# A GRU with an int8 layer behind it: inverse scales through a DRAM row instead of a TensorE transposition, and single transfers for h and the biases

**Trace summary.** One profiled execution on the slowest core, in us unless ns is written; L12 is line 12 of the kernel. 1 busy time (PEld: TensorE's weight loads), 2 busy tenths in 40 slices (PEclk: granted clock), 3 DMA queues, 4 the chain that ended last, 5 costly groups with the idle time before them and its releaser, 6 DMA issues.

```text
span 661.8 us, 10610 instructions
## 1 busy us (share of the span) xinstructions
PE 647.1 (98%) x3423; PEld 365.4 (55%) x3454; DVE 507.4 (77%) x1107; ACT 150.1 (23%) x334; POOL 301.5 (46%) x367
## 2 busy tenths in 40 slices
PE   8998999999999999999999999999999999999996
PEld 4654555655655655555655655655555655655543
DVE  6778778787787787778787787787778787786676
ACT  6413212121121312213121121312213121111111
POOL 1774435543544635435543544635435543532224
PEclk9999999999999999999999999999999999999999
DMA  9920111021111102111021111102011021121111
GB/s 285 324 67 0 33 33 49 17 63 32 32 48 47 48 16 62 33 32 48 16 63 32 32 48 47 48 16 63 32 32 48 16 63 32 33 64 33 33 32 49
DMA packets 21424, 34.69 MB, mean 52 GB/s; under 512 B 3232, under 2 KB 6688, under 8 KB 21408
## 3 DMA queue, kind: packets, MB, share of 16 engines
q1 hardware_dynamic: 21248, 34.29, 18.2%
q10 hardware_dynamic: 160, 0.20, 0.1%
HBM read 26.08 MB, written 8.39 MB: 52 GB/s over the span
## 4 chain that ended last, share of the span: by engine, by line
PE 91%; DVE 3%; POOL 2%; issue 1%; DMA 1%; SPq 1%; ACT 1%; DVEq 0%; POOLq 0%
PE ps_rz L914 34%; PE ps_gi_rz L1017 20%; PE ps_n L921 16%; PE ps_gi_n L1017 9%; PE ps_ffn L938 4%; PE ps_gi_d L1017 3%; PE ps_hT L901 2%; PE ps_gi_rz L893 2%; PE ps_hT L930 1%; DMA wih<-W_ih 1%; PE ps_gi_n L893 1%; PE ps_gi_rz L945 1%; DVE gi L589 1%; SPq L278 1%; DVE wih_lo L574 0%
## 5 line engine op out<-in xcount | busy, mean ns | idle before, releaser
L914 PE MATMUL ps_rz<-whh,hT 128*64 128x512 f32 x1024 | 233.9, 599 | 0.0
L439 POOL TENSOR_TENSOR zh<-rz,h 128x256 f32<-128x256 f32 x64 | 46.8, 731 | 313.5 <-ACT rz L526 313.5
L914 PEld LDWEIGHTS ps_rz<-whh,hT 128*64 128x64 f32 x1024 | 67.8, 136 | 133.1 <-issue 110.1
L921 PE MATMUL ps_n<-whh,hT 128*64 128x256 f32 x1024 | 121.4, 379 | 0.0
L921 PEld LDWEIGHTS ps_n<-whh,hT 128*64 128x64 f32 x1024 | 73.5, 137 | 64.3 <-issue 36.6
L526 ACT ACTIVATE rz<-ps_rz 128x512 f32<-128x512 f32 x64 | 38.2, 597 | 249.4 <-DVE ps_rz L822 249.4
L822 DVE TENSOR_TENSOR ps_rz<-ps_rz,gi 128x512 f32<-128x512 f32 x64 | 44.8, 699 | 46.5 <-PE ps_rz L914 46.5
L488 ACT ACTIVATE hT<-ps_hT 128x256 f32<-128x256 f32 x64 | 24.6, 384 | 122.7 <-PE ps_hT L901 122.7
L1017 PE MATMUL ps_gi_rz<-wih_hi,x_hi 128*128 128x512 f32 x112 | 49.9, 446 | 0.0
L532 ACT ACTIVATE ps_n<-ps_n 128x256 f32<-128x256 f32 x64 | 23.6, 368 | 112.2 <-DVE ps_n L840 112.2
L363 POOL TENSOR_TENSOR x_lo<-x_raw,x_hi 128x512 fp32r<-128x512 f32 x31 | 40.0, 1290 | 11.4 <-ACT x_hi L477 11.4
(11 more groups left out here) (165 smaller groups left out, 1089.1 us busy)
## 6 DMA issues: line engine op xcount, KB each, us to landing
x_raw<-x_cols SPq DMA_DIRECT2D x31, 256.0 KB, 2.6
x_tok<-x SPq DMA_DIRECT2D x62, 128.0 KB, 2.6
out<-y_tok SPq DMA_DIRECT2D x61, 128.0 KB, 2.3
wih<-W_ih SPq DMA_DIRECT2D x12, 256.0 KB, 4.9
whh<-W_hh SPq DMA_DIRECT2D x4, 512.0 KB, 7.9
whh<-W_hh SPq DMA_DIRECT2D x4, 256.0 KB, 9.7
wih<-b_ih SPq DMA_DIRECT2D x2, 256.0 KB, 3.8
wih<-b_hh SPq DMA_DIRECT2D x2, 256.0 KB, 4.7
```

The lines of the kernel that those rows point to most:

```text
L439: pool.tensor_tensor(zh[:], rz[:, HALF:RZ], h[:, s % 2], ALU.mult).then_inc(zh_ready, 1)
L914: last = pe.matmul(ps_rz[half * B:(half + 1) * B, :], hT[:, slot, 2 * j + kh], whh[:, k, half * RZ:(half + 1) * RZ], start=(i == 0), stop= ...
L921: last = pe.matmul(ps_n[half * B:(half + 1) * B, 0:HALF], hT[:, slot, 2 * j + kh], whh[:, k, N0 + half * HALF:N0 + (half + 1) * HALF], sta ...
```

**Old kernel.**

| | before |
|---|---|
| median time, us | 666.28 |
| profiled execution, us | 663.7 |
| its span, us | 661.8 |
| TensorE matmuls busy, us (share) | 647.1 (98%) |
| VectorE busy | 507.4 (77%) |
| GpSimd busy | 301.5 (46%) |
| ScalarE busy | 150.1 (23%) |
| TensorE's share of the chain that ended last | 91% |
| mean granted TensorE clock | 0.998 |

**Reference program.**

```python
def cell(h, x):                              # x, h: [64, 512]; W: [512, 1536]
    gi = x @ W_ih + b_ih
    gh = h @ W_hh + b_hh
    r = sigmoid(i_r + h_r); z = sigmoid(i_z + h_z)
    n = tanh(i_n + r * h_n)
    return (1.0 - z) * n + z * h             # hs[t], for t = 0..63
...
scale = maximum(max(abs(hs), axis=-1), 1e-7) / 127.0        # one per token
q = clip(round(hs / scale), -128, 127)
out = q @ weight.T * scale * w_scale[:, 0] + bias
return x + out.astype(float16)
```

**Patch.** The host hands over h, W_ih, W_hh, the int8 weights and the biases in the layout in which they lie on the chip, so that h and all biases come in one transfer each; W_hh's n part comes in two transfers instead of four. The token-wise biases of the block products are no longer loaded and added: ScalarE copies them from the sum that exists already. The inverse scales of a pair are stored by ScalarE to a row of a DRAM tensor, and in the next step loaded from it into all partitions; only one pair near the end keeps the transposition. Some operations move: the bias sum ahead of T3, the low part of T3 to GpSimd, the high part of T2 behind the first tanh, T4 one step earlier, and the low part of T1 one step later.

```diff
-            for half in range(2):
-                sp.dma_start(h[half * B:(half + 1) * B, 0], cond[:, half * HALF:(half + 1) * HALF]
-                             ).then_inc(h0_loaded, 16)
-            for vec, tile in ((b_ih, bias_rzn), (b_hh, bias_hh)):
-                gates = vec.rearrange("(a g h c) -> h a g c", a=1, g=3, h=2)
-                for half in range(2):
-                    sp.dma_start(tile[half * B:(half + 1) * B].rearrange("p (g c) -> p g c", g=3),
-                                 gates[half].broadcast_to([B, 3, HALF])).then_inc(biases_loaded, 16)
+            sp.dma_start(h[:, 0], h0[:]).then_inc(h0_loaded, 16)
+            sp.dma_start(bias_rows[:].rearrange("p v c -> p (v c)"),
+                         biases.rearrange("h (a c) -> h a c", a=1).broadcast_to([2, B, 6 * HALF])).then_inc(biases_loaded, 16)
+            sp.wait_ge(wih_loaded[5], 16)
+            for i in range(K):
+                sp.dma_start(whh_rz[:, i], W_hh_rz[:, i * N0:(i + 1) * N0]).then_inc(whh_rz_loaded[i], 16)
...
             def body(trip):
-                if isinstance(trip, int) and trip == 0:
-                    sp.wait_ge(t_lo_ready, 1)
-                    for vec, tiles in ((b_ih, (bias_first, bias_step)), (b_hh, (u2, u2_step))):
-                        gates = vec.rearrange("(a g h c) -> h a g c", a=1, g=3, h=2)
-                        for half in range(2):
-                            sp.dma_start(tiles[half].rearrange("p (g c) -> p g c", g=2),
-                                         gates[half][:, 0:2].broadcast_to([P, 2, HALF])).then_inc(tok_biases_loaded, 16)
...
-            def add_tok_biases():
-                pool.wait_ge(tok_biases_loaded, 64)
-                pool.tensor_tensor(bias_first, bias_first, u2, ALU.add).then_inc(tok_bias_sums, 1)
-                pool.tensor_tensor(bias_step, bias_step, u2_step, ALU.add).then_inc(tok_bias_sums, 1)
-                pool.wait_ge(tok_bias_sums, 2)
-                pool.tensor_tensor(bias_step, bias_step, bias_first, ALU.subtract).then_inc(tok_biases_ready, 1)
-
             split_x_lo(1, 1)
-            pool.wait_ge(wih_lo_ready, 3 * K)
-            make_t(T3)
-            pool.wait_ge(biases_loaded, 64)
+            pool.wait_ge(biases_loaded, 16)
             pool.tensor_tensor(bias_rzn[:, 0:RZ], bias_rzn[:, 0:RZ], bias_hh[:, 0:RZ], ALU.add
                                ).then_inc(biases_ready, 1)
+            pool.wait_ge(wih_lo_ready, len(PIECES))
+            make_t(T3)
             make_t(T1)
             pool.wait_ge(t_ready, 2)
             make_t(T2)
-            pool.wait_ge(h0_loaded, 32)
+            pool.wait_ge(t_hi_ready, 1)
+            pool.tensor_tensor(t_lo[:, T3], t_raw[T3], t_hi[:, T3].bitcast(F32), ALU.subtract).then_inc(t_lo_ready, 1)
+            pool.wait_ge(h0_loaded, 16)
...
                     split_s_lo(S2, 4 * trip + 4)
+                    if isinstance(trip, int) and trip == 0:
+                        pool.wait_ge(tok_biases_copied, 4)
+                        pool.tensor_tensor(bias_step, bias_step, bias_first, ALU.subtract).then_inc(tok_biases_ready, 1)
                 elif s == 1:
-                    if isinstance(trip, int) and trip == 0:
-                        add_tok_biases()
...
             copy_hT(0, 0)
             split_t_hi(T3, 1)
+            act.wait_ge(biases_ready, 1)
+            for half, tile in enumerate((bias_first, bias_step)):
+                for rows in HEADS:
+                    act.activation(tile[rows], bias_rzn[HEADS[half], 0:RZ], ACT.Copy).then_inc(tok_biases_copied, 1)
             split_t_hi(T1, 2)
-            split_t_hi(T2, 3)
...
                     act.activation(rz[:], ps_rz[:], ACT.Sigmoid).then_inc(rz_ready, 1)
+                    if s % 2 == 1 and is_pair(pair - 1) and not is_step(t, T - 1):
+                        act.wait_ge(inv_stored, 16 * pair)
+                        wait(act, scaled_ready, pair - 1)
+                        act.dma_start(inv_rows[:], inv_store[bass.ds(pair - 1, 1)].broadcast_to([P, P])).then_inc(inv_loaded, 16)
...
                         act.wait_ge(inv_ready, pair)
-                        wait(act, inv_cols_done, pair - 1)
-                        act.activation(inv_wide[:], ones[:], ACT.Copy, scale=inv[:]).then_inc(inv_wide_ready, 1)
+                        if is_step(t, T - 2):
+                            act.activation(inv_wide[:], ones[:], ACT.Copy, scale=inv[:]).then_inc(inv_wide_ready, 1)
+                        else:
+                            act.dma_start(inv_store[bass.ds(pair - 1, 1)].rearrange("a n -> n a"), inv[:]
+                                          ).then_inc(inv_stored, 16)
...
-                    dve.wait_ge(inv_cols_done, p + 1)
+                    if is_step(p, LAST - 1):
+                        dve.wait_ge(inv_cols_done, 1)
+                        inv_cols = last_inv_cols
+                    else:
+                        dve.wait_ge(inv_loaded, 16 * p + 16)
+                        inv_cols = inv_rows
...
                 elif s == 1:
-                    transpose_inv(2 * trip - 1)
                     p1(trip, 1)
...
                 else:
-                    transpose_inv(2 * trip)
                     for c in range(2):
                         p5(trip, c)
```

More of the change, by code:

```diff
@@ L25, in gru_int8_kernel @@
     PLAIN = 2
+    PIECES = [(k, i) for k in range(K) for i in range(3)]
     RING = BODY
@@ L40, in sem @@
             return ctx.enter_context(nc.semaphore(name))
-        whh = sb("whh", [P, K, G])
-        wih = sb("wih", [P, K, G])
+        whh_rz = sb("whh_rz", [P, K, N0])
+        whh_n = sb("whh_n", [P, K, RZ])
+        wih = sb("wih", [P, 3, K, RZ])
         wih_hi = sb("wih_hi", [P, K, G], F32R)
@@ L48, in gru_int8_kernel @@
         ffn_w = sb("ffn_w", [P, K, D], BF16)
-        bias_rzn = sb("bias_rzn", [P, 3 * HALF])
-        bias_hh = sb("bias_hh", [P, 3 * HALF])
+        bias_rows = sb("bias_rows", [P, 2, 3 * HALF])
+        bias_rzn, bias_hh = bias_rows[:, 0], bias_rows[:, 1]
         bias_hn = bias_hh[:, RZ:]
@@ L61, in gru_int8_kernel @@
         s_lo = sb("s_lo", [P, 4, 2, P], F32R)
-        b11, b12 = wih[:, 0:2, 0:RZ], wih[:, 0:2, RZ:N0]
-        b21, b22 = wih[:, 2:4, 0:RZ], wih[:, 2:4, RZ:N0]
+        b11, b12 = wih[:, 0, 0:2], wih[:, 1, 0:2]
+        b21, b22 = wih[:, 0, 2:4], wih[:, 1, 2:4]
         T1, T2, T3, T4 = range(4)
-        t_raw = [b11, b22, wih[:, 0:2, N0:], b21]
+        t_raw = [b11, b22, wih[:, 2, 0:2], b21]
         S1, S2, S3, S4 = range(4)
-        s_raw = [wih[:, i // 2, RZ + (i % 2) * HALF:RZ + (i % 2 + 1) * HALF].rearrange("p (c n) -> p c n", c=2)
+        s_raw = [wih[:, 1, i // 2, (i % 2) * HALF:(i % 2 + 1) * HALF].rearrange("p (c n) -> p c n", c=2)
                  for i in range(4)]
-        bias_first, bias_step = wih[:, 0, N0:], wih[:, 1, N0:]
+        bias_first, bias_step = wih[:, 2, 2], wih[:, 2, 3]
         p1_sum = sb("p1_sum", [P, RZ])[:]
-        u2, u2_step = wih[:, 2, N0:], wih[:, 3, N0:]
+        u2, u2_step = wih[:, 2, 0], wih[:, 2, 1]
         u3, v = u2, u2_step
[L76 to L81, removed]
+        tail_x = wih[:, 0, 0].rearrange("p (i c) -> p i c", i=2)
+        tail_y = wih[:, 0, 1].rearrange("p (i c) -> p i c", i=2)
+        tail_rounded = wih[:, 0, 2].rearrange("p (i c) -> p i c", i=2)
+        tail_clipped, tail_acc = wih[:, 0, 3, 0:HALF], wih[:, 0, 3, HALF:]
+        tail_scaled, wscale_half = wih[:, 2, 2, 0:HALF], wih[:, 2, 2, HALF:]
+        fbias_half = wih[:, 2, 3, 0:HALF]
         x_raw = sb("x_raw", [P, 2, K, P])
@@ L98, in gru_int8_kernel @@
         inv_wide = sb("inv_wide", [P, P])
+        inv_rows = sb("inv_rows", [P, P])
         scaled = sb("scaled", [P, K, P])
@@ L116, in gru_int8_kernel @@
         ps_gi_d, ps_ffn = bank("ps_gi_d"), bank("ps_ffn")
-        inv_cols = ps_hT[:, 2 * P:3 * P]
+        last_inv_cols = ps_hT[:, 2 * P:3 * P]
         def gi_bank(p, i):
@@ L125, in gru_int8_kernel @@
         gate = ps_n[:, HALF:]
-        wih_loaded = [sem(f"wih_loaded{piece}") for piece in range(3 * K)]
-        whh_rz_loaded = [sem(f"whh_rz_loaded{k}") for k in range(K)]
-        whh_n_loaded = [sem(f"whh_n_loaded{k}") for k in range(K)]
+        wih_loaded = [sem(f"wih_loaded{piece}") for piece in range(len(PIECES))]
+        whh_rz_loaded = [sem(f"whh_rz_loaded{i}") for i in range(K)]
+        whh_n_loaded = [sem(f"whh_n_loaded{j}") for j in range(2)]
         biases_loaded, h0_loaded = sem("biases_loaded"), sem("h0_loaded")
@@ L275, in _ @@
             load_x0(0)
-            for piece in range(3 * K):
-                k, cols = piece // 3, slice((piece % 3) * RZ, (piece % 3 + 1) * RZ)
-                sp.dma_start(wih[:, k, cols], W_ih[k * P:(k + 1) * P, cols]).then_inc(wih_loaded[piece], 16)
+            for piece, (k, i) in enumerate(PIECES):
+                sp.dma_start(wih[:, i, k], W_ih[:, (i * K + k) * RZ:(i * K + k + 1) * RZ]).then_inc(wih_loaded[piece], 16)
                 if piece == 1:
@@ L283, in _ @@
```

(84 more changed lines are left out.)

16 lines of the change are left out of this document (6 added, 10 removed).

**Forecast.** The prediction took TensorE, busy for 98% of the span, to bound the kernel; 1.8 + 1.9 + 0.3 = 4.0 us off 666.3 gave 662.3 us, range 659.0 to 666.0.

**Effect.** Change in run time: +2.2%.

The changed kernel takes 679.53 us (median of 6, 679.03 to 680.21) against 664.92 us before (median of 6, 663.52 to 666.30): slower, ratio 1.0217, 95% interval 1.0201 to 1.0234. The forecast was 662.3 us, in a range of 659.0 to 666.0. The profiled execution took 680.2 us, with a span of 678.3 us.

A forecast was written before the change was run, and what follows sets the result against it.

The forecast's parts named there:

- an earlier bias sum, 0.3 us: Before step 0: the earlier bias sum frees VectorE, but TensorE then has other products queued; counted as 0.3 us gained.
- the wait in the third step: TensorE idles 1.92 us for h behind GpSimd's token bias additions; most of this wait goes, 1.9 us gained.
- 1.8 us from the transpositions of the scales: On TensorE, thirty of thirty-one transpositions of the inverse scales go, each costing about 0.06 us: 1.8 us gained.
- a load's landing: The inverse scales' load starts a few microseconds before its reader and lands in about 2.6 us, so stays off the path.
- The way to the other side: ScalarE's issues delay tanh or hT's copy, about 0.3 us in each of 30 pairs: 9 us, 671 us; slower had 0.13.

**Why the prediction was wrong.**

**The main cause of the loss.** The change loads all biases in one transfer whose source has an outermost size of 2, and that transfer takes 25.8 us from issue to landing, with W_hh queued behind it. The kernel before with this one transfer and nothing else took 681.01 us against 665.25 us, 15.8 us more; the changed kernel with the biases in two transfers took 666.38 us against 665.25 us. In the changed kernel TensorE stood still for 13.4 us for W_hh, and GpSimd for 20.4 us for the biases. The wait that ended last there was GpSimd's: the bias sum, three differences and a low part stood in its queue from 35.4 us on, ahead of a product that the end of step 0 needs. In the kernel before with the one transfer it was TensorE's wait for W_hh, with the products behind it at about half the clock, 6.54 us instead of 3.65 us. Whichever of the two ended last, the loss was about the same.

**Why this transfer is slow.** Its outermost size is what counts. With an own row for each partition but still two groups the kernel took 680.68 us; with 128 rows in one run 662.88 us (the kernel before took 664.99 us beside both). Never more than 4 of its packets were in flight, against 16 to 18 where the source had 16 or 128 rows or came in two transfers. Two engines with 64 packets each, one after another at 308 ns, need 64 x 0.308 = 19.7 us; the records span 20.6 us, so 1.9 packets are in flight on average. The Trainium skill, on the page "DMA: Bandwidth & Descriptors", section "Why a DMA increments its semaphore by 16 and not by 1", says that a transfer runs on the largest number of engines up to 16 that divides the slowest dimension (above size 1) of both access patterns. By that rule the size of 2 gives two engines; the trace agrees, with at most 4 packets in flight and 41 to 59 GB/s in the stretch in which little else ran.

**Why W_hh is late with it.** W_hh's pieces were issued 0.8 us after the biases and landed 24.7 to 26.0 us after their issue. With the biases in two transfers they landed after 11.1 to 13.0 us in the same new layout. So the layout is not what made them late. That their shares on two busy engines waited behind the bias packets fits these runs, but it is not shown: no record here names a packet's engine.

**The step that failed: "an earlier bias sum, 0.3 us".** The prediction took the rearranged start as a gain of 0.3 us, because the bias sum moves ahead of other work on GpSimd. It put the transfers at the start at nothing, without a reason, though the biases and W_hh on SyncE's queue were what the change touched there. In place of the 0.3 us gained, the end of step 0 came 17.7 us later. With the biases in two transfers and the transposition back, the end of step 0 was still 1.8 us later than before. With the one transfer from 128 rows it was 1.1 us later. So the rearranged start was no gain in these variants either; GpSimd's longer queue ahead of step 0 is on the chain that ended last with two transfers and the transposition as well.

**The step that held: the wait in the third step.** The prediction expected 1.9 us of TensorE's wait for h to go, as the token biases are no longer loaded and added on GpSimd. From the end of the second step to the end of the third it took 12.00 us before and 10.02 us after: 2.0 us.

**The step that was not there: 1.8 us from the transpositions of the scales.** A transposition does cost 0.06 us in its step: the distance from the n products to the second projection product fell from 2.22 to 2.16 us. But the sum over thirty of them appears in no run. With the one bias transfer from 128 rows, where no late store held a tanh, the kernel fell back by 0.2 us against the kernel before from the end of the third step to the end: the steps that lost a transposition were about 0.04 us shorter, the others about 0.05 us longer. Why the others grew stays open. That this variant came near the forecast, 662.88 us against 664.99 us before, is luck in the sum: in its timeline the start and step 0 lost 1.1 us, the third step gave back 2.1 us, nothing came from the transpositions, and the last transposition of h came 0.9 us earlier in all. And where a store was late, the DRAM row that carries the inverse scales cost more than the transposition: with two bias transfers the kernel took 666.38 us with the row and 664.01 us with the transposition, 2.4 us less, where the prediction's sum makes it 1.8 us more. ScalarE works in order and waits for the store with the tanh behind it. The stores landed 7.2 to 10.8 us after their issue in that kernel, and eleven of 64 tanhs came after 2.0 to 2.7 us instead of 1.8 us. VectorE's waits for the loads, 18.6 us in 14 places there, cost little by themselves: with 128 bias rows they were 14.8 us in 14 places, and the kernel fell back by no more than those 0.2 us. The prediction had priced a load's landing at the 2.6 us of the loads before (the row's loads took a median of 4.4 us in the changed kernel) and had not priced the store's. In the changed kernel itself this part was small, 0.7 us from the end of the third step to the end; one tanh there was put down to a late store, 2.3 us after ScalarE's work before it instead of 1.8 us.

**The way to the other side that was named, and the real one.** The prediction feared that ScalarE's issues would delay the tanh in every pair, to 671 us. An issue took 0.36 us and fitted into a wait of 1.80 us. It was not the issue but the wait for the store ahead of the load's issue that held a tanh, and only in some steps. What made the kernel slower was one transfer at the start.

**What stays open.** Why stores were late often with two bias transfers and with sixteen rows and never with 128 rows is not shown. An outermost size of 4 (four equal groups of rows, each row read 32 times) gave 676.45 us and a landing after 23 us, not the 13 us that half the work per engine gives. A packet took 531 ns there. While biases from rows that are read again came in, all transfers together were slower: 181 to 282 GB/s with sixteen rows, and mostly 390 to 430 GB/s with 128 rows. This may have stretched the variant with four rows; four groups without repeated rows were not tried.

**What to carry to other kernels.**

One transfer for several is no gain by itself: look at the outermost size of its source, and where it is small (two halves, a few repeated rows), split it by that dimension or give it an outermost size of 16, or better of 128 with a row for each partition, as measured here. Price the transfers at the start by what reads them and by what is queued behind them, above all the weights that the first step waits for. A round trip through DRAM is to be priced by the landing of its store, and an engine that works in order should not wait for it ahead of work that is on the path.

**What the runs showed of the hardware.**

- A store of 128 pieces of 4 bytes per pair, 30 times in the kernel, doubled the DMA engines' busy share in the loop, from 0.15 to 0.30 at the same 40 GB/s, and moved the landing of the 256 KB loads of x from 2.7 to 6.3 us, in the kernel with two bias transfers and the transposition. The store itself took 6.5 to 9.8 us to land in that run.
- While one transfer from sixteen rows, each read 8 times, came in, all transfers together moved 181 to 282 GB/s for about 4 us, against 348 to 427 GB/s next to that stretch; with one from 128 rows, one for each partition, they moved 395 to 452 GB/s while it came in.
- After TensorE had stood still from about 23 us on in the changed kernel, its granted clock went from 1.00 to 0.82 in the window to 30 us and to 0.50 after it, and the first products of step 0 took 5.92 us instead of 3.65 us.
